# Expert outputs of a small vision tower: two DRAM sums for blocks 0 to 14, one-hot products for the last two, one store of the output

### Which function is being tuned?

```python
x = layernorm(h).reshape(-1, D)                    # 592 tokens, D = 192
weights, sel = top_k(softmax(x @ router_w.T), 2)   # two of 8 experts for each token
# every (token, chosen expert) pair is a row; its value is
row = gelu(x[token] @ w1[expert]) @ w2[expert] * weight     # 192 -> 768 -> 192
out = h + zeros((592, D)).at[token].add(row)       # each token gets the sum of its two rows
```

### What does the change do?

- Two more DRAM tensors, `even_sum` and `odd_sum` (720 rows of 192), are set to zero behind the slots. Blocks 0 to 14 are scattered in turn to one and the other, so that a scatter waits for the landing of the one before the last.
- The last two blocks (15 and 16) are not scattered. VectorE makes one-hot matrices from their token numbers (`make_spread`), ScalarE and VectorE split `y` in a high and a low part, and TensorE multiplies both with the one-hots into PSUM, ten products of 192 columns for each block (`spread_out`).
- The two sums are loaded back, added to `res` with what stands in PSUM, and the output is stored once, in three DMAs, at the end. The early store of `res` is gone.
- `take_row_rest` of block 4 comes ahead of one split of weights. The new tiles take the room of tiles that are no longer used.

```diff
--- before.py
+++ after.py
@@ -72,7 +72,10 @@
 HELD = 8
 NEEDED = [0, 1] + [NB - min(k * -(-TOK // 128), k + (2 * TOK - k) // 128) for k in range(E - 2, 0, -1)]
 JUNK = TOK
-OUT_ROWS = TOK + 128
+SUM_ROWS = TOK + 128
+
+
+SPREAD = NB - 2
 
 
 W_H, W_L, W_M, W_2 = 0, F, 2 * F, 3 * F
@@ -87,10 +90,11 @@
 C_LOW = C_TOP + FIRST
 C_IOTA = C_LOW + FIRST
 C_TOK = C_IOTA + 128
-C_END = C_TOK + T
-
-
-def vit_tower(nc, xT, embed_w, pos_w, ident_w, att_a, att_b, att_r, route_w, prefix_w, expert_w, empty_w, slots, out):
+C_TILE = C_TOK + T
+C_END = C_TILE + T
+
+
+def vit_tower(nc, xT, embed_w, pos_w, ident_w, att_a, att_b, att_r, route_w, prefix_w, expert_w, empty_w, slots, even_sum, odd_sum, out):
     ctx = ExitStack()
     with ctx:
         def sb(name, shape, dt=F32):
@@ -119,9 +123,17 @@
         mhalf = sb("mhalf", [128, 1])
         table_probe = sb("table_probe", [128, 1])
         res = sb("res", [128, T, D])
-        x3 = sb("x3", [128, T, 2 * D], F32R)
-        w_round = sb("w_round", [64, 2, F], F32R)
-        pay = sb("pay", [128, T, P_END])
+        with ExitStack() as gathered_from:
+            x3 = gathered_from.enter_context(nc.sbuf_tensor("x3", [128, T, 2 * D], F32R))
+        summed = sb("summed", [128, 2, T, D])
+        with ExitStack() as splitting:
+            w_round = splitting.enter_context(nc.sbuf_tensor("w_round", [64, 2, F], F32R))
+        spread = sb("spread", [128, 2, T, 128], F32R)
+        sb("rest_of_round", [128, 2 * F - 2 * T * 128])
+        with ExitStack() as sending:
+            pay = sending.enter_context(nc.sbuf_tensor("pay", [128, T, P_END], F32))
+        y_split = sb("y_split", [128, 2, 2, D], F32R)
+        sb("rest_of_pay", [128, T * P_END - 2 * 2 * D])
         lmax = sb("lmax", [128, T])
         lg = sb("lg", [128, T, E])
         pe_ = sb("pexp", [128, T, E])
@@ -153,6 +165,8 @@
         expert_of = sb("expert_of", [1, NB], I32)
         chances = sb("chances", [128, FIRST + 2, E])
         slot_gate = sb("slot_gate", [128, NB])
+        token = sb("token", [128, 2])
+        token_in_tile = sb("token_in_tile", [128, 2, T])
 
         with ExitStack() as until_routed:
             def routed_sb(name, shape, dt=F32):
@@ -247,7 +261,15 @@
         x_high_taken = sem("x_high_taken")
         x_rest_taken = sem("x_rest_taken")
         holds_zero = sem("holds_zero")
-        out_stored = sem("out_stored")
+        stored = [sem("stored_even"), sem("stored_odd")]
+        sums_cleared = sem("sums_cleared")
+        part_landed = [sem("even_landed"), sem("odd_landed")]
+        out_landed = sem("out_landed")
+        spread_ready = sem("spread_ready")
+        y_high = sem("y_high")
+        y_split_ready = sem("y_split_ready")
+        spread_done = sem("spread_done")
+        out_ready = sem("out_ready")
         pool_const = sem("pool_const")
         spare_ready = sem("spare_ready")
         embed_done = sem("embed_done")
@@ -310,7 +332,6 @@
         down_done = sem("down_done")
         y_low_done = sem("y_low_done")
         y_ready = sem("y_ready")
-        out_started = sem("out_started")
         dve_step = sem("dve_step")
 
         def y_tile(t):
@@ -355,24 +376,31 @@
             load(0)
             load(1)
             sp.dma_start(slots[:, :], empty_w).then_inc(slots_cleared, 16)
+            for total in (even_sum, odd_sum):
+                sp.dma_start(total[:, :], empty_w[0:SUM_ROWS, 0:D]).then_inc(sums_cleared, 16)
 
             sp.wait_ge(o_turned, 4)
             sp.wait_ge(y_done, T)
             for e in range(2, E):
                 load(e)
-            for t in range(T):
-                n = 128 if t < T - 1 else LAST
-                sp.wait_ge(ve_ready[2], t + 1)
-                sp.dma_start(out[128 * t:128 * t + n, :], res[0:n, t, :]).then_inc(out_started, 16)
 
             sp.wait_ge(gather_done, 2 * NQ)
             sp.wait_ge(scattered, 16 * 2 * T)
             sp.dma_start(tag_rows[:], slots[0:128 * FIRST, P_ROW:P_END].rearrange("(b p) c -> p b c", p=128)).then_inc(tags_landed, 16)
             for b in range(FIRST, NB):
                 if b - HELD >= FIRST:
-                    sp.wait_ge(out_stored, 16 * (b - HELD + 1))
+                    sp.wait_ge(stored[b % 2], 16 * ((b - HELD) // 2 + 1))
                 sp.dma_start(held_rows[:, b % HELD, :], slots[128 * b:128 * (b + 1), :]).then_inc(row_landed[b % HELD], 16)
-            sp.wait_ge(out_stored, 16 * NB)
+            for k in (1, 0):
+                sp.wait_ge(stored[k], 16 * len(range(k, SPREAD, 2)))
+                sp.dma_start(summed[:, k, 0:T - 1, :], (even_sum, odd_sum)[k][0:128 * (T - 1), :].rearrange("(t p) d -> p t d", p=128)).then_inc(part_landed[k], 16)
+                sp.dma_start(summed[0:LAST, k, T - 1, :], (even_sum, odd_sum)[k][128 * (T - 1):TOK, :]).then_inc(part_landed[k], 16)
+            for at, (t, n) in enumerate(((0, 2), (2, 2))):
+                sp.wait_ge(out_ready, at + 1)
+                sp.dma_start(out[128 * t:128 * (t + n), :].rearrange("(t p) d -> p t d", p=128), res[:, t:t + n, :]).then_inc(out_landed, 16)
+            sp.wait_ge(out_ready, 3)
+            sp.dma_start(out[128 * (T - 1):TOK, :], res[0:LAST, T - 1, :]).then_inc(out_landed, 16)
+            sp.wait_ge(out_landed, 16 * 3)
 
         @block.gpsimd
         def _(pool):
@@ -444,13 +472,12 @@
                 round_rows(e)
             pool.wait_ge(w_rows, 4)
 
-            for b in range(NB):
+            pool.wait_ge(sums_cleared, 32)
+            for b in range(SPREAD):
                 pool.wait_ge(y_ready, b + 1)
-                if b == 0:
-                    pool.wait_ge(out_started, 16 * T)
-                else:
-
-                    pool.wait_ge(out_stored, 16 * b)
+
+                if b >= 2:
+                    pool.wait_ge(stored[b % 2], 16 * (b // 2))
                 if b < FIRST:
                     where = tag_rows[:, b, 0:1].bitcast(I32)
                     pool.wait_ge(gate_ready, 1)
@@ -458,8 +485,8 @@
                     pool.wait_ge(y_scaled, b + 1)
                 else:
                     where = held_rows[:, b % HELD, P_ROW:P_PROB].bitcast(I32)
-                nc.gpsimd.indirect_dma_start(out=out[:, :], out_offset=bass.IndirectOffsetOnAxis(ap=where, axis=0),
-                                             in_=y[:, b % 4, :], in_offset=None, compute_op=ALU.add).then_inc(out_stored, 16)
+                nc.gpsimd.indirect_dma_start(out=(even_sum, odd_sum)[b % 2][:, :], out_offset=bass.IndirectOffsetOnAxis(ap=where, axis=0),
+                                             in_=y[:, b % 4, :], in_offset=None, compute_op=ALU.add).then_inc(stored[b % 2], 16)
 
         @block.scalar
         def _(act):
@@ -612,6 +639,11 @@
                     return
                 act.wait_ge(gate_ready, b - FIRST + 2)
                 nc.scalar.activation(y_low[:, b % 2, :], tokP[:, b % 2, D:2 * D], ACT.Copy, scale=slot_gate[:, b:b + 1]).then_inc(y_low_done, 1)
+
+            def split_y_high(b):
+
+                act.wait_ge(y_ready, b + 1)
+                nc.scalar.copy(y_split[:, b - SPREAD, 0, :], y[:, b % 4, :]).then_inc(y_high, 1)
 
             def take_row_high(b):
 
@@ -649,7 +681,10 @@
                         split_expert(e, (part,))
                 if b + 2 == FIRST:
                     take_row_high(FIRST)
+                if b == NB - 1:
+                    split_y_high(NB - 2)
             scale_low(NB - 1)
+            split_y_high(NB - 1)
 
         @block.tensor
         def _(pe):
@@ -987,6 +1022,22 @@
                                    skip_group_check=True)
                 mm.then_inc(down_done, 1)
 
+            def spread_out(b):
+
+                k = b - SPREAD
+                pe.wait_ge(spread_ready, k + 1)
+                for part_of_y in range(2):
+                    if part_of_y == 0:
+                        pe.wait_ge(y_high, k + 1)
+                    else:
+                        pe.wait_ge(y_split_ready, k + 1)
+                    for t in range(T):
+                        at = featP[:, 0, t // 2, D * (t % 2):D * (t % 2 + 1)] if t < 4 else featP[:, 1, 0, 0:D]
+                        mm = pe.matmul(at, spread[:, k, t, :], y_split[:, k, part_of_y, :], start=(k == 0 and part_of_y == 0 and t % 2 == 0),
+                                       stop=(k == 1 and part_of_y == 1), skip_group_check=True)
+                        if k == 1 and part_of_y == 1 and t in (1, 3, 4):
+                            mm.then_inc(spread_done, 1)
+
             gather(0)
             fill(3)
             up(0)
@@ -999,11 +1050,14 @@
                     turn_rows(b + 2)
                 if b + 1 < NB:
                     up(b + 1)
+                else:
+                    spread_out(NB - 2)
                 if b + 2 < NB:
                     choose(b + 2)
                 down(b)
                 if b + 2 == FIRST:
                     turn_rows(FIRST)
+            spread_out(NB - 1)
 
         @block.vector
         def _(dve):
@@ -1289,6 +1343,29 @@
```

(51 more changed lines are left out.)

### What does the profiler show before the change?

One profiled execution on the slowest core, in us unless ns is written; L12 is line 12 of the kernel. 1 busy time (PEld: TensorE's weight loads), 2 busy tenths in 40 slices (PEclk: granted clock), 3 DMA queues, 4 the chain that ended last, 5 costly groups with the idle time before them and its releaser, 6 DMA issues.

```text
span 182.4 us, 3514 instructions
## 1 busy us (share of the span) xinstructions
PE 153.3 (84%) x1206; PEld 143.9 (79%) x1206; DVE 115.1 (63%) x310; ACT 98.6 (54%) x204; POOL 72.5 (40%) x74
## 2 busy tenths in 40 slices
PE   7699999999999998589898699999999999970000
PEld 7578787999999987589898699999999999970000
DVE  1047687875657895898599999768866666430000
ACT  2051388987721256881769859777555555530000
POOL 8113137800001352147759745553333333442342
PEclk9999999999999999999999999999999999999555
DMA  6999940000000089999917021212233232222222
GB/s 178 270 374 393 468 195 0 0 5 2 0 4 4 0 257 385 375 374 374 307 57 165 21 25 22 21 24 23 44 48 46 44 50 22 22 22 25 22 22 22
DMA packets 15459, 21.48 MB, mean 118 GB/s; under 512 B 1754, under 2 KB 13098, under 8 KB 15410
## 3 DMA queue, kind: packets, MB, share of 16 engines
q1 hardware_dynamic: 12546, 18.62, 30.4%
q0 software_dynamic: 2896, 2.62, 10.3%
HBM read 18.16 MB, written 4.83 MB: 126 GB/s over the span
## 4 chain that ended last, share of the span: by engine, by line
PE 36%; DMA 28%; DVE 18%; issue 7%; ACT 5%; SPq 2%; POOLq 1%; POOL 1%; DVEq 0%
DMA out<-y,held_rows 24%; PE featP L960 5%; PE turnP L746 4%; DMA x_sb<-xT 4%; PE featP L793 4%; PE tokP L681 3%; PE featP L852 3%; PE featP L772 3%; PE tokP L984 3%; PE featP L907 2%; DVE ew L1110 1%; DVE hl L1297 1%; DVE ew L1107 1%; ACT ew L514 1%; PE tokP L986 1%
## 5 line engine op out<-in xcount | busy, mean ns | idle before, releaser
L960 PE MATMUL featP<-ew,xs 128*128 (+1 forms) x170 | 34.0, 345 | 1.7 <-ACT xs L621 1.7
L461 POOL DMA_INDIRECT out<-y,held_rows x13 | 20.3, 1558 | 37.0 <-DMA out<-y,held_rows 34.3
L984 PE MATMUL tokP<-ew,hh 128*128 (+1 forms) x102 | 30.4, 360 | 2.2 <-DVE hl L1297 2.0
L960 PEld LDWEIGHTS featP<-ew,xs 128*128 128x128 f32 x170 | 29.0, 188 | 2.1 <-issue 1.9
L392 POOL TENSOR_TENSOR rstd<-ve,mhalf 128x1 f32<-128x1 f32 x15 | 9.4, 623 | 43.6 <-DVE ve L1027 43.6
L986 PE MATMUL tokP<-ew,hl 128*128 (+1 forms) x102 | 25.6, 251 | 0.0
L597 ACT ACTIVATE act_full<-featP 128x768 f32<-128x768 f32 x17 | 13.8, 813 | 16.1 <-PE featP L960 16.1
L984 PEld LDWEIGHTS tokP<-ew,hh 128*128 128x128 f32 x102 | 19.1, 188 | 3.8 <-issue 3.8
L986 PEld LDWEIGHTS tokP<-ew,hl 128*128 128x128 f32 x102 | 19.4, 191 | 0.0
L1297 DVE TENSOR_TENSOR hl<-turnP,hh 128x384 fp32r<-128x384 f32 x34 | 17.3, 551 | 1.5 <-ACT hh L605 1.5
L1304 DVE SCALAR_TENSOR_TENSOR y<-tokP,slot_gate,y_low 128x192 f32<-128x192 f32 x13 | 5.4, 418 | 18.6 <-ACT y_low L614 18.4
(11 more groups left out here) (198 smaller groups left out, 349.7 us busy)
## 6 DMA issues: line engine op xcount, KB each, us to landing
w_raw<-expert_w SPq DMA_DIRECT2D x8, 768.0 KB, 11.5
w_raw<-expert_w SPq DMA_DIRECT2D x8, 576.0 KB, 11.3
slots<-empty_w SPq DMA_DIRECT2D x1, 1708.5 KB, 15.3
x_sb<-xT SPq DMA_DIRECT2D x4, 384.0 KB, 7.2
held_rows<-slots SPq DMA_DIRECT2D x13, 100.5 KB, 2.1
embed_sb<-embed_w SPq DMA_DIRECT2D x2, 288.0 KB, 3.7
wa<-att_a SPq DMA_DIRECT2D x1, 418.0 KB, 7.0
x_sb<-xT SPq DMA_DIRECT2D x2, 192.0 KB, 3.9
```

What stands on the lines that cost most here:

```text
L461: nc.gpsimd.indirect_dma_start(out=out[:, :], out_offset=bass.IndirectOffsetOnAxis(ap=where, axis=0), in_=y[:, b % 4, :], in_offset=None, ...
L960: mm = pe.matmul(featP[:, 1, half, 0:F // 2], xs[:, q % 2, g, c], up_cols(b, part + F // 2 * half), start=(k == 0), stop=(k == len(terms) ...
L984: pe.matmul(tokP[:, b % 2, 0:2 * D], hh[:, c], down_cols(b, j, 2), start=(j == 0), stop=(j == FC - 1), skip_group_check=True)
```

### What were the times without the change?

| | us |
|---|---|
| time, median of 3 runs | 185.49 (185.09 to 186.2) |
| time of the profiled execution | 184.19 |
| its span in the trace | 182.4 |
| busy: TensorE / VectorE / ScalarE / GpSimd | 153.3 / 115.1 / 98.6 / 72.5 |

### Did it help?

Run time went down by 3.1%.

| | before | after |
|---|---|---|
| time, median of 4 runs, us | 185.29 (184.15 to 186.2) | 177.81 (176.56 to 178.17) |
| ratio, with its 95% interval | | 0.9685 (0.9635 to 0.9735) |
| profiled execution: time / span, us | 184.19 / 182.4 | 177.72 / 175.8 |
| busy TensorE / VectorE / ScalarE / GpSimd, us | 153.3 / 115.1 / 98.6 / 72.5 | 160.8 / 121.4 / 99.2 / 70.7 |

The medians lie 7.5 us apart. Here the difference is large: the quotient of the two medians is 0.960, while 0.9685 is 5.8 us of the 183.84 us that was the median of 19 more executions of the kernel before, against 184.15 to 186.2 in the table. The spans of the two profiled executions differ by 6.6 us. So the gain is some 6 us, rather than the 7.5 of the medians.

What follows compares the result with a forecast made beforehand. The accumulating scatter was taken to set the end; freed, TensorE's delayed last y at 167.5 plus tail terms gave span 175.2, 7.2 less than 182.4, bringing 185.5 to 178.3 us; range 176.0 to 181.0, 8 times in 10.

Steps and rivals of the forecast that it cites:

- The forecast of the freed scatters: Scatters two at a time: block 14 lands near 162 us, its sum back near 164, behind TensorE.
- the load back: Load of block 14's sum after its landing near 162 us: back near 164.
- The clearing: Zeroing the two sums (1.1 MB) falls into idle DMA time behind the slots: no change before block 15.
- The delay on TensorE: Last down waits for the low part of y 15: starts near 165.1 us instead of 162.54, 2.6 later.
- the length of the last `down` and of the last products: Tail: last down from 165.1 us, last y at 167.5; ten products covered by the 1.1 us even-sum add.
- The sum: Tail terms from the last y at 167.5 us: 0.4, 0.7, 1.1, 1.4, 2.7, 1.4, giving a span of 175.2.
- the end: After the last add: store 2.7 us (2.1 landed for 100.5 KB, plus issue), then end 1.4.
- The way to a slower kernel: Two accumulations share one queue, block 14 still lands at 172.5: time 184.4, with clearing delay 187.4; slower 0.03.

### Why was the prediction right?

**What made the kernel faster.** In the kernel before, each accumulating scatter waited for the landing of the one ahead, 4.2 us apiece, which is TensorE's pace of 4.3 us a block. The scatters had started late (block 0 was issued 9.4 us behind the start of its y, block 4 9.9 us), could make nothing up, and block 16 was issued 12.5 us behind its own; one slow landing, 4.7 us for block 13, added 1.2 of this. With two sums a scatter waits only for the one before the last: by block 6 the scatters had caught up, and block 14 was issued 0.7 us behind the start of its y, against 11.8 before. That this is the main cause is shown by the run with two sums and one-hots in which each scatter waited for the one ahead: it took 183.05 us, ratio 0.9932 (0.9893 to 0.9970), against 0.9685 for the change. So of the gain of 3.15% only 0.7% is left without the overlap. That the lag is carried, not made up, with the one-at-a-time wait is seen in the kernel before itself (9.9 us at block 4, 12.5 at block 16). It is seen again in the kernel before with GpSimd's scaling of the first blocks moved ahead of the wait: 1.56 us won at block 4 were 1.41 at block 16 and 1.4 in the span. That is one execution against one; the times gave a ratio of 0.9952 (0.9912 to 0.9991), a gain hardly clear of nothing. The wait for the landing can't simply be dropped on one sum: the Trainium skill, "DMA: Bandwidth & Descriptors", "Rules for kernel authors", warns that a write that lands between an accumulating DMA's read and its write of the same bytes is lost. No run here shows it, as no kernel here overlaps two on one sum.

**What the one-hots add.** With all 17 blocks scattered to two sums the kernel took 180.11 us, ratio 0.9806 (0.9733 to 0.9879). Taking the last two out of the scatters is worth the difference to 0.9685, some 2.2 us; the intervals overlap by a little, so this share is less sure than the first. Alone, with the old wait, the one-hots and the second sum brought 0.8 us: while the lag stands, the end hangs on block 14's landing, and the load back, the adds and the late store take up what two scatters less give back.

**The forecast of the freed scatters held, but for the load back.** Block 14 was to land near 162 and its sum to be back near 164. Its scatter was issued at 158.61 and had landed when the load of its sum was issued at 162.24; the load landed 3.3 us later, at 165.5, since 384 KB took 3.3 us where I had taken 2.1 from a load of 100.5 KB. It cost nothing, because VectorE came to that add only at 170.25.

**The clearing was free.** The two sums were cleared by 30.5 us (issued at 15.39 and 16.02, landed 13.4 and 14.5 us later), for the most part where the DMA engines had been idle. The slices full of the weights' loads moved 363 to 390 GB/s, where before they moved 374 to 385, and with all blocks scattered to two cleared sums block 4's y started at 113.94 us, no later than the 114.60 of before.

**The delay on TensorE was right, 2.3 us for 2.6.** TensorE works in order, and the last `down` stood behind the products of block 15, whose low part waits for VectorE: it started 3.3 us behind the transposes, where before it started 1.0 behind. With those products put behind the last `down`, it started 1.0 behind the transposes again, and the kernel took 175.10 us, ratio 0.9546 (0.9445 to 0.9648); from block 14's y to the end of the span it took 14.3 us, against 17.9 in the changed kernel. So the order cost it 3.6 us in the tail, the 1.7 us of the clock (below) among them.

**Missed: the length of the last `down` and of the last products.** The sum took the last `down` at its old length. It took from its start to the last y 3.65 us for 2.41, since the granted clock fell to 1.2 GHz (0.50 from 166 us on) inside it, and the adds out of PSUM then waited 0.5 us for products that ran at that clock. With the waits filled by products of zeros the same stretch took 2.42 us and the tail 1.7 us less.

**Missed: the end.** The sum had 2.7 us for the store and 1.4 us for the end behind it, 4.1 together. From the last add (173.26) to the end of the span it was 2.5: the last store was issued at 173.50 and landed 1.9 us later, which counts the issue in, and 0.4 us followed. The 1.4 us that stood behind the landing of the last scatter before was not to be carried over to a store; why it is longer there stays open.

**How it came out even.** The last `down` started 0.4 us later than forecast: its delay was 0.3 less, but the blocks before it ran 0.7 later (block 14's y started at 157.91 for 157.25 before), which had been taken as unchanged. Then 1.2 and 0.5 were lost to the clock, and 1.6 were too many at the end: 175.2 + 0.4 + 1.2 + 0.5 - 1.6 = 175.7, measured 175.8. So the two large misses cancelled, and the span was forecast 0.6 us too short. Yet the time, 178.3 forecast and 177.8 measured, was forecast too long. The sum was made from the rows of an execution of 184.19 us, but its 7.2 us were taken off the median of 185.5; off 184.19 they give 177.0, where the profiled execution of the changed kernel took 177.72. That the number is so close is therefore partly luck; the mechanism was right, the terms of the tail were only right in sum.

**The way to a slower kernel didn't happen.** The prediction's strongest rival was that two accumulations in flight share a queue and gain nothing. Blocks 3 and 4 were issued 1.9 us apart, and the slowest of the 15 landings took 4.1 us, where the median is 3.6; from block 6 on they don't overlap at all.

### What carries over to other kernels?

A serial chain beside a busy engine isn't hidden because its step is as long as the engine's: a late start is then carried to the end in full, while a little slack in the chain (here a second accumulator, so that a step may overlap the next) takes the whole lag away. In a tail, ask what stands in order ahead of the last big piece of work: small work that waits for another engine belongs behind it, for its wait and for the clock that can fall in such waits.

### What did the runs show of the hardware?

- The granted clock fell to 1.2 GHz inside a product run of the tail although TensorE had waited only twice in the tail before it, 0.96 and 0.95 us; with those waits filled it stayed at 2.4 GHz up to 170 us. With block 15's products moved, TensorE waited 1.01 us ahead of the last `down` and 0.66 ahead of the last products, and the clock stayed at 2.4 GHz up to 172 us.
- A second fall of the clock lies ahead of the expert blocks, between 70 and 85 us, and it comes and goes. The granted clock of the stretch from 75 to 80 us was 1.00 in the profiled executions of the kernel before and of three of the variants (all blocks scattered; scaling ahead; waits filled), 0.71 in that of the change, and 0.50 in those with the old wait put back and with block 15's products moved. The y of block 4 started at 114.60 us before, at 113.94 with all blocks scattered, at 115.15 in the change and at 115.70 with the old wait put back. The sums are cleared in runs with and without the fall, so the clearing isn't its cause; what decides it stays open. Single executions differ by it by 1 to 2 us at block 4 (115.15 and, with block 15's products moved, 115.84, against 114.06 with the waits of the tail filled), more than some terms of the tail.
- A scatter of 128 rows of 768 bytes took 3.6 us from issue to landing in the median (3.5 to 4.1), with some overlap at the start of the blocks, and 3.5 before (3.4 to 4.7), without any.
